# Second layer's attention on one core: who issues two kinds of loads, and how the query is made

## The chip, the cores and the metric

One Trainium2 chip; the kernel runs on one of its cores. The metric is the device time of one execution, in microseconds (us); lower is better. The 16 x 512 tokens of width 128 pass two layers, each an attention and a mixture of experts.

## The reference, cut to what matters

The change is in the attention of the second layer. Per head (16 of width 8, latents of 32):

```python
q_lat = q @ q2l_w.T + q2l_b
k_lat = k @ kv2l_w.T + kv2l_b
q_lat = q_lat * cos + _rotate_half(q_lat) * sin
k_lat = k_lat * cos + _rotate_half(k_lat) * sin
q_for_k = q_lat @ wqk_w.T + wqk_b
att = jnp.einsum('bhql,bhkl->bhqk', q_for_k, k_lat) * L ** (-0.5)
att = softmax(att over the keys up to the query's own)
```

`_rotate_half` swaps the two elements of each pair and negates one. A causal mask cuts the keys behind the query.

## The kernel before, in words

`attend_latent` (from line 1857 on) works in **units**: one unit is one batch element and one group of 4 heads, so 64 units, 4 to a batch. A unit has four **steps**, kb = 0 to 3, one for each block of 128 keys. Every engine runs its own program over the steps (`all_steps`), with offsets: in the steps of unit u, TensorE also makes the maxima of unit u+2 (`LEAD`), the latents of unit u+5, and once per batch the query and key projections of x of unit u+7; `with_v` runs two steps behind (`LAG`). A start of 28 steps fills this pipeline.

What happens in a unit, by engine:

- **TensorE**, `step` from line 2459 on. kb 0: `project_x` "q8" (once in four units), scores of heads 0 and 1 (L2361), `project` "z" (L2399, the query's latent of unit u+5), `turn_m` (L2444, a transpose of the row maxima of unit u+1), scores 2, `with_v` (L2433), scores 3, maxima (L2383 and L2386). kb 1: scores, maxima, `project` "ka" and "kb" (the key's latent, plain and turned), `project_x` "k8" (once in four units), `with_v`. kb 2: scores, maxima, `with_v`, the transposes of `turn_out` (L2456). kb 3: scores, two maxima products, `make_q`, a third maxima product, `with_v`, a fourth.
- **make_q** (L2419, L2420): the query is wqk^T (z cos) minus the turned wqk^T (z sin), two full float32 products of 128x512 that add up in a bank of PSUM. Every full float32 product of this shape has two records in the trace. "z", "ka" and "kb" are float32r products, one record each.
- **VectorE**: `mix_z` (L2276) multiplies the bank of "z" by cos and by sin, after adding the bias; `mix_k` (L2266) does so with the banks of "ka" and "kb"; `leave_m` (L2299, L2301) splits the transposed maxima in two rows; `largest` (L2247, L2252) takes the maxima. The four banks `ps_m` are one ring: each item's product waits until the bank's item four places earlier is drained. The places are worked out from `ORDER`.
- **ScalarE**, `step` from line 2187 on: the exponentials of the scores (`weigh`, L2173), four in kb 0, four in kb 1, two in kb 2, one in kb 3; the high parts of the key and the query (L2216, L2201); the copy of the attention's output `o` (L2222) as the last thing of kb 1; in kb 3 `leave_q` (L2185), and once per batch the high parts of x (L2209). Scores and query share a ring of three banks (`ps_s`), so each product there waits for the reading of the third before it: `make_q` waits for the first exponential of kb 2 of its own unit.
- **GpSimd**, `step` from line 2122 on: low parts (L2129, L2133, L2145), the key's sum (L2139), the causal cut (L2153), and in kb 1 and kb 2 one `scatter` each: two small copies and an indirect DMA (L2112, L2114, L2118).
- **SyncE** issues the DMAs in the order of its program: kb 0: two row loads (L2054), then `place`: 12 DMAs (L2041) that lay out the parts of unit u+3 as `qk`, which wait for the last scores of unit u-1. kb 1: two DMAs of the rows of maxima for unit u+1 (L2066), which wait for `leave_m`; three DMAs of the parts of x for unit u+6 (L2078), which "z" of that unit waits for. kb 2: the load of v (L2028). kb 3: once per batch the store (L2086).

Of the kernel before, what the change touches and what calls it, by code (L numbers as in the profile page):

```python
# [23 lines left out]
F32 = mybir.dt.float32  # L24
# [146 lines left out]
def load_constants(nc, layer, d, w):  # L171

    with ExitStack() as ctx:
# [40 lines left out]
        for s, x, lb in (("q", "cqb", "q2lbx"), ("k", "ckb", "kv2lbx")):  # L214
            def bias(eng, p, s=s, lb=lb):
# [4 lines left out]

        fold(P, P, [(t["rot"], w["wqk"])],
             lambda eng, p: [eng.tensor_scalar(w["wqkr"][:, :], p, -1.0, None, ALU.mult)])
        fold(P, P, [(t["kv2lrep"], t["l2orep"])],
# [14 lines left out]
        def latent_weights(dve):  # L238


            for i, (s, out) in enumerate((("q", "wzq"), ("k", "wzk"))):
                for part in range(2):
                    rows, plain = one_group(s, part)
                    dve.tensor_copy(w[out][rows, :], plain)
                rows, plain = one_group(s, 2)
                dve.tensor_copy(rest[rows, i, :], plain).then_inc(split, 1)
                dve.wait_ge(split, 2 * i + 1)
                dve.tensor_tensor(w[out][rows, :], plain, rest[rows, i, :], ALU.subtract).then_inc(split, 1)
            dve.wait_ge(split, 4)
            turned = w["wzr"][:, :].rearrange("p (j two) -> p j two", two=2)  # L250
            plain = w["wzk"][:, :].rearrange("p (j two) -> p j two", two=2)
            dve.tensor_scalar(turned[:, :, 0], plain[:, :, 1], -1.0, None, ALU.mult)
            dve.tensor_copy(turned[:, :, 1], plain[:, :, 0])

# [1602 lines left out]
def attend_latent(nc, L, w):  # L1857
# [18 lines left out]
    with ExitStack() as ctx:  # L1876
# [33 lines left out]
        x_hi, x_lo, x_in = S("x_hi"), S("x_lo"), [S(f"x_in{g}") for g in range(GROUPS)]  # L1910
        summed, q_hi, q_lo, k_hi, k_lo = S("summed"), S("q_hi"), S("q_lo"), S("k_hi"), S("k_lo")
        s_mm, exps, pv, o_copied, o_inv = S("s_mm"), S("exps"), S("pv"), S("o_copied"), S("o_inv")
# [53 lines left out]
        def m_items(qb):  # L1966

            return 1 if qb == 0 else 2 if qb == 1 else GH

        ORDER = [((7, "q8"), (5, "z"), (1, "turn"), (LEAD, 0)),  # L1970
                 ((LEAD, 0), (5, "ka"), (LEAD, 1), (5, "kb"), (7, "k8")),
# [50 lines left out]
        with nc.Block() as block:  # L2022
            @block.sync
            def _(sp):
# [19 lines left out]

                def step(b, offset):
                    _, g, kb, _, u = at(b, offset)
                    if kb == 0 and inside(u, UNITS):

                        if isinstance(u, int) and u == 0:
                            sp.wait_ge(rows_zero, 1)  # L2050
                        half = (GROUPS // 2) * at(b, offset)[0] + g // 2
                        wait(sp, row_out[g % 2], 32 * half)
                        for c in range(2):
                            sp.dma_start(tile_rows[:, g % 2, c, 0:P],  # L2054
                                         xn_view[bass.ds(u, 1)].rearrange("o p n -> (o p) n")
                                         ).then_inc(row_in[g % 2], 16)
# [3 lines left out]
                    if kb == 1 and inside(u + 1, UNITS):  # L2060
                        mg = unit_at(b, offset, 1)[1]

                        sp.wait_ge(drained, item(b, offset - 1, "turn")[0] + 1)
                        for part in range(2):
                            dst = q[mg][M_ROW + part:M_ROW + part + 1, :, :].bitcast(F32)
                            sp.dma_start(dst.rearrange("part h (t n) -> part (h t) n", n=P), mT[:, mg % 2, part, :]  # L2066
                                         ).then_inc(m_in[mg], 16)
                    if kb == 2 and inside(vu, UNITS):
                        load_v(vb, vg)
                    xb, xg, xu = unit_at(b, offset, 6)  # L2070
                    if kb == 1 and inside(xu, UNITS):
                        if inside(xu - GROUPS, UNITS):
                            carried(sp, (x_lo, 1), (x_lo, 2 * (xb + 1)),
                                    (filled, item(b, offset - 3 * TPB, "kb")[0] + 1))
                        else:
                            carried(sp, (x_lo, 1), (x_lo, 2 * (xb + 1)))
                        for i, chosen in enumerate(X_SLOTS):
                            sp.dma_start(x8[xg][i * X_ROWS:(i + 1) * X_ROWS].bitcast(F32),  # L2078
                                         x_parts[xg * X_ROWS:(xg + 1) * X_ROWS, chosen, :].bitcast(F32)
                                         ).then_inc(x_in[xg], 16)  # L2080
# [12 lines left out]
            def _(pool):  # L2093
# [28 lines left out]
                def step(b, offset):  # L2122
# [4 lines left out]
                    if kb == 1 and inside(fu, UNITS):  # L2127
                        pool.wait_ge(k_hi, fu + 1)
                        pool.tensor_tensor(parts[:, side, K_LO], k_sum[:, :], parts[:, side, K_HI], ALU.subtract  # L2129
                                           ).then_inc(k_lo, 1)  # L2130
                    if kb == 2 and inside(fu, UNITS):
                        pool.wait_ge(q_hi, fu + 1)
                        pool.tensor_tensor(parts[:, side, Q_LO], q_sum[:, :], parts[:, side, Q_HI], ALU.subtract  # L2133
                                           ).then_inc(q_lo, 1)
# [7 lines left out]
                    if kb == 0 and xg == 0 and inside(xu, UNITS):  # L2142
                        for i in range(2):
                            pool.wait_ge(x_hi, 2 * xb + i + 1)
                            pool.tensor_tensor(x_parts[:, X_LO[i], :], x_made[:, i, :], x_parts[:, X_HI[i], :],  # L2145
                                               ALU.subtract).then_inc(x_lo, 1)
                    if kb in (1, 2) and inside(u, UNITS):
                        scatter(nb, g, kb - 1)
                    if inside(n, STEPS):
# [12 lines left out]
            def _(act):  # L2162
# [24 lines left out]
                def step(b, offset):  # L2187
# [29 lines left out]
                    if kb == LAG - 1 and inside(u - 1, UNITS):  # L2217

                        act.wait_ge(pv, TPB * u)
                        if inside(u - 2, UNITS):  # L2220
                            act.wait_ge(filled, item(b, offset + 1 - TPB, "out")[0] + 1)
                        act.activation(o[:, :], ps_o[:, :], ACT.Copy).then_inc(o_copied, 1)  # L2222

                all_steps(act, step)

            @block.vector
            def _(dve):
# [40 lines left out]

                def mix_z(b, offset):
# [4 lines left out]
                    bank = drain(b, offset, "z")  # L2274
                    for i, angle in enumerate(("cos", "sin")):
                        ins = dve.scalar_tensor_tensor(z_mixed[:, i, :], bank[:, :], w["baq"][:, g:g + 1],  # L2276
                                                       w[angle][:, :], ALU.add, ALU.mult)
                    ins.then_inc(drained, 1)

# [39 lines left out]
                def step(b, offset):  # L2319
                    kb = at(b, offset)[2]  # L2320
                    if kb == 0:
                        leave_x(b, offset, 0, "q8")
                        mix_z(b, offset)
                        leave_m(b, offset)
# [15 lines left out]
            def _(pe):  # L2340
# [49 lines left out]
                def project(b, offset, j):  # L2390
# [6 lines left out]
                    bank = next_bank(b, offset, j)  # L2397
                    weights, i = {"z": ("wzq", 0), "ka": ("wzk", 1), "kb": ("wzr", 1)}[j]
                    pe.matmul(bank[:, :], w[weights][:, :], x8[g][:, i, :], start=True, stop=True  # L2399
# [11 lines left out]
                def make_q(b, offset):  # L2411

                    u = unit_at(b, offset, 5)[2]
                    if not inside(u, UNITS):
                        return
                    pe.wait_ge(drained, item(b, offset - 3, "z")[0] + 1)
                    number, r = s_item(b, offset, "q")
                    wait(pe, exps, number - S_BANKS + 1)
                    pe.matmul(ps_s[r][:, :], w["wqk"][:, :], z_mixed[:, 0, :], start=True, stop=False)  # L2419
                    pe.matmul(ps_s[r][:, :], w["wqkr"][:, :], z_mixed[:, 1, :], start=False, stop=True  # L2420
                              ).then_inc(s_mm, 1)

# [36 lines left out]
                def step(b, offset):  # L2459
# [6 lines left out]
                    if kb == 0:  # L2466
                        scores(b, offset, 1)
                        project(b, offset, "z")
                        turn_m(b, offset)
                        scores(b, offset, 2)  # L2470
# [29 lines left out]
def build(nc, d, out):  # L2500

    with ExitStack() as ctx:
        sb, _, _ = alloc(nc, ctx)
        w = {n: sb(n, [P, P]) for n in ("ident", "tri", "wv1", "wqk", "wqkr", "cprojT", "ones", "wcq", "wck")}
        for n in ("wzq", "wzk", "wzr"):
            w[n] = sb(n, [3 * GH * HD, P], F32R)
# [5 lines left out]
        for n in ("cos", "sin"):  # L2512
            w[n] = sb(n, [P, HEADS * LAT])
        for n in ("baq", "bak", "bbk"):
            w[n] = sb(n, [P, GROUPS])
# [118 lines left out]
```

## Time and profile before

| | us |
|---|---|
| median of 3 runs | 3093.47 (3092.59 to 3096.2) |
| the profiled execution | 3091.65 |
| its span, first to last instruction | 3089.8 |
| busy TensorE, matmul | 2686.0 (87%) |
| busy VectorE | 1944.0 (63%) |
| busy ScalarE | 1424.5 (46%) |
| busy GpSimd | 1114.0 (36%) |

The profile's times count from the span's start. Busy shares are means over stages with different limits, and instructions that issue DMAs are not counted as busy: an engine's queue can be full while the engine shows idle. In a row, what stands in brackets is the idle time of the engine ahead of the instruction, and what ended it. The rows of the timeline merge neighbours of one line; for those the end of the last is start plus duration.

### The profile page before, as it was taken

The page shows a single profiled execution, that of the slowest core. Times are in us where ns is not written, and L with a number is a line of the kernel's source. Part 1 is how long each engine was busy: PE and PEld are TensorE (multiplying, and loading weights), DVE is VectorE, ACT ScalarE, POOL GpSimd, SP SyncE. Part 2 cuts the span into 40 slices and gives each one's busy share as a digit, 9 for nine tenths or more (in the row PEclk, how much of TensorE's full clock was granted, in tenths as well). Part 3 has the DMA queues.
Part 4 walks back from the last instruction along what each step waited for, and adds up shares of the span by engine and source line. Part 5 has one row for each costly group of instructions (what it writes and reads, how often), then busy time and mean ns, then how long its engine had stood idle before and what let it go on. Part 6 is the DMA issues. An engine that isn't in the chain of part 4 may idle for free. (4 is left out here: it accounts for less than half of the span.)

```text
span 3089.8 us, 62503 instructions
## 1 busy us (share of the span) xinstructions
PE 2686.0 (87%) x15886; PEld 1836.9 (59%) x15886; DVE 1944.0 (63%) x4721; ACT 1424.5 (46%) x2253; POOL 1114.0 (36%) x1622
## 2 busy tenths in 40 slices
PE   3749999999999879999673899999999997999984
PEld 2525555555554469999561555555555555999974
DVE  3688888888888513322375777777777773333327
ACT  1316666666666512222361455556555554444431
POOL 1031111111111235540012566666676663555100
PEclk9869999999999979999755899999999999999996
DMA  6834444444444377662591777777777774777439
GB/s 225 269 80 71 72 72 68 72 71 74 70 68 71 59 264 212 210 204 70 149 308 46 174 171 176 170 177 174 172 174 174 175 172 127 231 229 227 124 97 279
DMA packets 518972, 465.58 MB, mean 151 GB/s; under 512 B 120336, under 2 KB 378224, under 8 KB 516592
## 3 DMA queue, kind: packets, MB, share of 16 engines
q1 hardware_dynamic: 473040, 396.42, 54.3%
q0 software_dynamic: 20000, 55.68, 5.1%
q10 hardware_dynamic: 25856, 12.59, 1.4%
q8 instruction: 33, 0.54, 0.1%
q14 instruction: 43, 0.35, 0.0%
HBM read 221.14 MB, written 115.41 MB: 109 GB/s over the span
## 5 line engine op out<-in xcount | busy, mean ns | idle before, releaser
L1539 DVE TENSOR_REDUCE d_maxima<-d_ps_m 128x1 f32<-128x512 f32 x1024 | 675.9, 687 | 106.9 <-PE d_ps_m L1612 96.5
L1504 ACT ACTIVATE d_probs<-d_ps_s 128x1024 f32<-128x1024 f32 x512 | 503.7, 1022 | 369.3 <-PE d_ps_s L1593 369.3
L2173 ACT ACTIVATE d_probs<-d_ps_s 128x512 f32<-128x512 f32 (+1 forms) x704 | 373.1, 561 | 244.8 <-PE d_ps_s L2361 243.4
L1612 PE MATMUL d_ps_m<-d_k,d_q 96*128 96x512 f32 x1024 | 397.6, 432 | 19.8 <-DVE d_ps_o L1520 19.3
L1018 PEld LDWEIGHTS c_ps_y<-c_down,c_hT 128*128 128x128 f32 x3328 | 405.1, 192 | 11.0
L1018 PE MATMUL c_ps_y<-c_down,c_hT 128*128 128x128 f32 x3328 | 405.7, 275 | 0.0
L1007 PE MATMUL c_ps_h<-c_xT,c_up 128*128 128x256 f32 x1664 | 401.0, 385 | 0.0
L2252 DVE CUSTOM_DVE_ANT_0 d_masked<-d_ps_m,mask 128x384 f32<-128x384 f32 (+1 forms) x512 | 302.7, 621 | 140.4 <-PE d_ps_m L2386 137.9
L1042 POOL DMA_INDIRECT routed<-c_y,c_tags x288 | 277.2, 963 | 287.8 <-DVE c_y L1117 213.6
L1472 POOL DMA_INDIRECT slots_in<-d_rows,d_index x128 | 124.0, 969 | 691.4 <-DMA d_rows<-xn 632.4
L1612 PEld LDWEIGHTS d_ps_m<-d_k,d_q 96*128 96x128 f32 x1024 | 196.0, 192 | 276.0 <-DVE d_maxima L1539 220.9
L1593 PE MATMUL d_ps_s<-d_q,d_k 98*128 98x512 f32 x1024 | 333.0, 407 | 0.0
L1007 PEld LDWEIGHTS c_ps_h<-c_xT,c_up 128*128 128x128 f32 x1664 | 304.9, 193 | 33.8
L1628 PE MATMUL d_ps_o<-d_probs,d_v 128*9 128x512 f32 x2048 | 267.7, 594 | 33.6 <-ACT d_o L1513 33.0
L2361 PE MATMUL d_ps_s<-d_qk 98*128 98x512 f32 (+3 forms) x1024 | 286.5, 352 | 5.2 <-ACT d_probs L2173 4.7
L2386 PE MATMUL d_ps_m<-d_qk 96*128 96x128 f32 (+3 forms) x1024 | 288.6, 364 | 0.5 <-DVE d_k_mixed L2266 0.2
L1070 ACT ACTIVATE c_hT<-c_ps_h,c_up 128x256 f32<-128x256 f32 x416 | 162.9, 474 | 226.7 <-PE c_ps_h L1007 226.7
L1065 ACT ACTIVATE c_hT<-c_ps_h 128x1024 f32<-128x1024 f32 x104 | 106.4, 1023 | 313.8 <-PE c_ps_h L1007 313.8
L2386 PEld LDWEIGHTS d_ps_m<-d_qk 96*128 96x128 f32 x1024 | 172.8, 192 | 126.6 <-DVE d_maxima L2252 58.7
L2153 POOL TENSOR_SCALAR_AFFINE_SELECT d_probs<-d_probs 128x512 f32<-128x512 f32 x256 | 162.8, 636 | 155.7 <-ACT d_probs L2173 151.5
L2361 PEld LDWEIGHTS d_ps_s<-d_qk 98*128 98x128 f32 x1024 | 171.5, 190 | 61.3 <-issue 35.3
L1593 PEld LDWEIGHTS d_ps_s<-d_q,d_k 98*128 98x128 f32 x1024 | 185.4, 191 | 37.8 <-ACT d_probs L1504 2.2
(291 smaller groups left out, 3474.9 us busy)
## 6 DMA issues: line engine op xcount, KB each, us to landing
d_qk<-d_parts SPq DMA_DIRECT2D x768, 128.0 KB
c_down<-in_down SPq DMA_DIRECT2D x152, 256.0 KB
d_x<-d_x_parts SPq DMA_DIRECT2D x192, 128.0 KB, 2.5
c_up<-in_up SPq DMA_DIRECT2D x76, 258.0 KB
c_up<-in_up SPq DMA_DIRECT2D x76, 256.0 KB
c_rows<-slots_in SPq DMA_DIRECT2D x144, 132.0 KB, 2.6
d_q<-q SPq DMA_DIRECT2D x128, 128.0 KB
d_rows<-xn SPq DMA_DIRECT2D x256, 64.0 KB, 2.6
```

The costliest lines, as they stand in the source:

```text
L1007: mm = pe.matmul(ps_h[s][:, j * SLOTS:(j + 1) * SLOTS], up[:, i, j * P:(j + 1) * P], xT[:, s, :], start=True, stop=True)
L1018: mm = pe.matmul(out, hT[:, s, j, a * P:(a + 1) * P], down[:, i, j, :], start=(j == 0), stop=(j == FB - 1))
L1042: pool.indirect_dma_start(L.routed, bass.IndirectOffsetOnAxis(ap=tags[:, i, a, 0:1].bitcast(I32), axis=0), y[:, i, a, :], None).then_inc(r ...
L1504: act.activation(probs[:, offset % PROBS, 2 * pair:2 * pair + 2, 0:wide], pair_scores(kb, pair), ACT.Exp, scale=L.scale).then_inc(exps, 1)
L1539: dve.tensor_reduce(maxima[:, h, qb:qb + 1], ps_m[r][:, :], AX.X, ALU.max).then_inc(drained, 1)
L1593: mm = pe.matmul(out_ps, k[g][0:M_ROW + 2, h, kb * P:(kb + 1) * P], q[g][0:M_ROW + 2, h, first(kb):SEQ], start=True, stop=True)
L1612: mm = pe.matmul(bank[:, 0:wide], q[g][0:M_ROW, h, qb * P:(qb + 1) * P], k[g][0:M_ROW, h, 0:wide], start=True, stop=True)
L1628: mm = pe.matmul(ps_o[32 * h:32 * h + VC, first(kb):SEQ], v[:, g, kb, h, :], probs[:, offset % PROBS, h, 0:SEQ - first(kb)], start=(kb == ...
L2173: act.activation(probs[kb][:, i * heads:(i + 1) * heads, :], ps_s[r][:, 0:heads * wide].rearrange("p (h n) -> p h n", h=heads), ACT.Exp, s ...
L2252: dve.tensor_tensor_reduce(masked_scores[:, item(b, offset, i)[1], 0:width(qb)], bank[:, 0:width(qb)], w["mask"][:, SEQ - width(qb):SEQ], ...
L2361: mm = pe.matmul(ps_s[r][:, j * wide:(j + 1) * wide], k[g][0:M_ROW + 2, h, kb * P:(kb + 1) * P], q[g][0:M_ROW + 2, h, first(kb):SEQ], star ...
L2386: mm = pe.matmul(bank[:, j * wide:(j + 1) * wide], q[g][0:M_ROW, h, qb * P:(qb + 1) * P], k[g][0:M_ROW, h, 0:wide], start=qb >= 2, stop=j ...
```

## The change

SyncE gives up the DMAs of the maxima's rows and of the parts of x; ScalarE issues them at the end of its kb 1, behind the copy of `o`. A third weight, `wrq` (the query's latent weights with each pair turned, like `wrk` for the key, which is the old `wzr`), gives the turned latent of the query: TensorE makes it by a product "zr" straight behind "z". VectorE multiplies "z" by cos and "zr" by sin, each with its own bias. GpSimd adds the two halves in kb 1, in front of the cut, and `make_q` is one product of the sum. GpSimd's scatters move from kb 1 and kb 2 to kb 0 and kb 2. In the set-up, the fold that made `wqkr` is replaced by a fold of a bias with 4 columns, and the turning is done for two weights.

```diff
-        fold(P, P, [(t["rot"], w["wqk"])],
-             lambda eng, p: [eng.tensor_scalar(w["wqkr"][:, :], p, -1.0, None, ALU.mult)])
+        fold(P, GROUPS, [(t["rot"], w["baq"])], copy_to(w["bbq"][:, :]))
...
-        ORDER = [((7, "q8"), (5, "z"), (1, "turn"), (LEAD, 0)),
+        ORDER = [((7, "q8"), (5, "z"), (5, "zr"), (1, "turn"), (LEAD, 0)),
...
@@ SyncE's step: the blocks of L2066 and L2078 under kb == 1 are taken out @@
@@ GpSimd's step @@
+                    if kb == 1 and inside(ku, UNITS):
+                        pool.wait_ge(drained, item(b, offset - 1, "zr")[0] + 1)
+                        pool.tensor_tensor(z_mixed[:, 0, :], z_mixed[:, 0, :], z_mixed[:, 1, :], ALU.add
+                                           ).then_inc(z_summed, 1)
...
-                    if kb in (1, 2) and inside(u, UNITS):
-                        scatter(nb, g, kb - 1)
+                    if kb in (0, 2) and inside(u, UNITS):
+                        scatter(nb, g, kb // 2)
...
@@ ScalarE's step, behind the copy of o @@
+                    if kb == 1 and inside(u + 1, UNITS):
+                        mg = unit_at(b, offset, 1)[1]
+                        act.wait_ge(drained, item(b, offset - 1, "turn")[0] + 1)
+                        for part in range(2):
+                            dst = q[mg][M_ROW + part:M_ROW + part + 1, :, :].bitcast(F32)
+                            act.dma_start(dst.rearrange("part h (t n) -> part (h t) n", n=P), mT[:, mg % 2, part, :]
+                                         ).then_inc(m_in[mg], 16)
+                    xb, xg, xu = unit_at(b, offset, 6)
+                    if kb == 1 and inside(xu, UNITS):
...
+                        for i, chosen in enumerate(X_SLOTS):
+                            act.dma_start(x8[xg][i * X_ROWS:(i + 1) * X_ROWS].bitcast(F32),
...
@@ VectorE's mix_z(b, offset, j) @@
-                    for i, angle in enumerate(("cos", "sin")):
-                        ins = dve.scalar_tensor_tensor(z_mixed[:, i, :], bank[:, :], w["baq"][:, g:g + 1],
-                                                       w[angle][:, :], ALU.add, ALU.mult)
-                    ins.then_inc(drained, 1)
+                    i, bias, angle = (0, "baq", "cos") if j == "z" else (1, "bbq", "sin")
+                    dve.scalar_tensor_tensor(z_mixed[:, i, :], bank[:, :], w[bias][:, g:g + 1], w[angle][:, :],
+                                             ALU.add, ALU.mult).then_inc(drained, 1)
...
@@ TensorE's make_q @@
-                    pe.wait_ge(drained, item(b, offset - 3, "z")[0] + 1)
+                    pe.wait_ge(z_summed, u + 1)
...
-                    pe.matmul(ps_s[r][:, :], w["wqk"][:, :], z_mixed[:, 0, :], start=True, stop=False)
-                    pe.matmul(ps_s[r][:, :], w["wqkr"][:, :], z_mixed[:, 1, :], start=False, stop=True
-                              ).then_inc(s_mm, 1)
+                    pe.matmul(ps_s[r][:, :], w["wqk"][:, :], z_mixed[:, 0, :], start=True, stop=True).then_inc(s_mm, 1)
...
@@ TensorE's step, kb == 0 @@
                         project(b, offset, "z")
+                        project(b, offset, "zr")
                         turn_m(b, offset)
```

## Rows read from the trace of the kernel before

**Rows 1.** Page, part 1: busy us, share of the span, instructions.

```profile
PE 2686.0 (87%) x15886; PEld 1836.9 (59%) x15886; DVE 1944.0 (63%) x4721; ACT 1424.5 (46%) x2253; POOL 1114.0 (36%) x1622
```

**Rows 2.** Windows, start and steady part: PE, PEld, DVE, ACT, POOL busy; clock; DMA share; GB/s.

```profile
1671.00:1726.40 55.40, 37.79 (x82) 18.99 (x81) 27.94 (x60) 9.52 (x17) 21.27 (x17) 0.65 0.57 130
1726.40:2521.40 795.00, 749.19 (x4607) 442.99 (x4606) 612.81 (x1589) 461.59 (x897) 536.97 (x778) 1.00 0.73 174
```

**Rows 3.** Timeline, the transposes of the maxima, one per unit: start, duration.

```profile
2100.30 0.27 PE L2444 MATMUL d_ps_m<-ident,d_maxima 128*16 128x128 f32 x1
...
2113.82 0.27 PE L2444 MATMUL d_ps_m<-ident,d_maxima 128*16 128x128 f32 x1
...
2155.27 0.28 PE L2444 MATMUL d_ps_m<-ident,d_maxima 128*16 128x128 f32 x1
```

**Rows 4.** Timeline, SyncE's queue over one unit.

```profile
2100.20 7.68 SPq L2041 DMA_DIRECT2D d_qk<-d_parts  x12
...
2107.99 1.20 SPq L2066 DMA_DIRECT2D d_qk<-d_mT  x2
...
2109.36 1.95 SPq L2078 DMA_DIRECT2D d_x<-d_x_parts  x3
...
2111.58 0.62 SPq L2028 DMA_DIRECT2D d_v<-v  x1
...
2112.91 0.83 SPq L2054 DMA_DIRECT2D d_rows<-xn  x2
```

**Rows 5.** Timeline, TensorE and VectorE from kb 3 into the next kb 0.

```profile
2108.49 0.67 PE L2386 MATMUL d_ps_m<-d_qk 96*128 96x512 f32 x2
2108.99 1.02 PE L2419 MATMUL d_ps_s<-d_z_mixed,wqk 128*128 128x512 f32 x2
2109.86 1.02 PE L2420 MATMUL d_ps_s<-d_z_mixed,wqkr 128*128 128x512 f32 x2
...
2112.14 0.64 PE L2361 MATMUL d_ps_s<-d_qk 98*128 98x512 f32 x2
2112.45 0.69 DVE L2252 CUSTOM_DVE_ANT_0 d_masked<-d_ps_m,mask 128x512 f32<-128x512 f32 x1 [0.49 <-PE d_ps_m L2386]
...
2113.49 0.49 PE L2399 MATMUL d_ps_m<-d_x,wzq 96*128 96x512 f32 x1 [0.71 <-DMA d_x<-d_x_parts]
...
2113.85 0.47 PE L2361 MATMUL d_ps_s<-d_qk 98*128 98x512 f32 x1
```

**Rows 6.** Tile view of `d_x`: idle time of its readers by releaser, us and times.

```profile
  DMA d_x<-d_x_parts: 69.7, 67
```

**Rows 7.** Timeline, ScalarE: the copy of `o` ends kb 1, two exponentials are kb 2.

```profile
2105.58 0.59 ACT L2222 ACTIVATE d_o<-d_ps_o 128x512 f32<-128x512 f32 x1
...
2106.05 1.09 ACT L2173 ACTIVATE d_probs<-d_ps_s 128x512 f32<-128x512 f32 x2
```

**Rows 8.** Source views, DMA issues, min/median/max ns: L1057 twice, L970 as the first.

```profile
L1057 ACTq DMA_DIRECT2D shared<-c_y x3: 458/472/475, 1462.2 to 1469.6; - x3
...
L970 SPq DMA_DIRECT2D c_rows<-xn x3: 373/373/379, 1462.2 to 1469.6; - x3
...
L1057 ACTq DMA_DIRECT2D shared<-c_y x3: 378/378/379, 2942.2 to 2949.6; - x3
```

**Rows 9.** Source view of L60, ScalarE's sequencer, 2105.0 to 2106.5.

```profile
L60 ACTq EVENT_SEMAPHORE  x1: 17/17/17, 2105.7 to 2105.7; - x1
```

**Rows 10.** Timeline, ScalarE in the one unit of four with x.

```profile
2141.15 1.15 ACT L2209 ACTIVATE d_x_parts<-d_x_made 128x512 fp32r<-128x512 f32 x2 [1.48 <-DMA d_x<-d_x_parts]
```

**Rows 11.** Timeline, GpSimd: an indirect DMA with the wait ahead, the key's sum.

```profile
2109.57 0.99 POOL L2118 DMA_INDIRECT slots_in<-d_rows,d_index  x1 [0.87 <-ACT d_probs L2173]
...
2111.18 1.28 POOL L2139 TENSOR_TENSOR d_k_sum<-d_k_mixed 128x512 f32<-128x512 f32 x1
```

**Rows 12.** Timeline, the start: SyncE's first placing, and the "z" behind it.

```profile
1692.08 7.63 SPq L2041 DMA_DIRECT2D d_qk<-d_parts  x12
...
1703.46 0.79 PE L2399 MATMUL d_ps_m<-d_x,wzq 96*128 96x512 f32 x1 [6.21 <-DMA d_x<-d_x_parts]
```

More of the change, by code:

```diff
@@ L249, in latent_weights @@
             dve.wait_ge(split, 4)
[L250 to L253, printed above, removed]
+            for s in "qk":
+                turned = w["wr" + s][:, :].rearrange("p (j two) -> p j two", two=2)
+                plain = w["wz" + s][:, :].rearrange("p (j two) -> p j two", two=2)
+                dve.tensor_scalar(turned[:, :, 0], plain[:, :, 1], -1.0, None, ALU.mult)
+                dve.tensor_copy(turned[:, :, 1], plain[:, :, 0])
         with nc.Block() as block:
@@ L1910, in attend_latent @@
         x_hi, x_lo, x_in = S("x_hi"), S("x_lo"), [S(f"x_in{g}") for g in range(GROUPS)]
[L1911 removed]
+        z_summed, summed, q_hi, q_lo, k_hi, k_lo = S("z_summed"), S("summed"), S("q_hi"), S("q_lo"), S("k_hi"), S("k_lo")
         s_mm, exps, pv, o_copied, o_inv = S("s_mm"), S("exps"), S("pv"), S("o_copied"), S("o_inv")
@@ L2059, in step @@
                         place(b, offset)
[L2060 to L2067, printed above, removed]
                     if kb == 2 and inside(vu, UNITS):
                         load_v(vb, vg)
[L2070 to L2080, printed above, removed]
                     if kb == 3:
@@ L2222, in step @@
                         act.activation(o[:, :], ps_o[:, :], ACT.Copy).then_inc(o_copied, 1)
+                    if kb == 1 and inside(u + 1, UNITS):
[7 more added lines that the diff above has]
+                    if kb == 1 and inside(xu, UNITS):
+                        if inside(xu - GROUPS, UNITS):
+                            carried(act, (x_lo, 1), (x_lo, 2 * (xb + 1)),
+                                    (filled, item(b, offset - 3 * TPB, "kb")[0] + 1))
+                        else:
+                            carried(act, (x_lo, 1), (x_lo, 2 * (xb + 1)))
+                        for i, chosen in enumerate(X_SLOTS):
+                            act.dma_start(x8[xg][i * X_ROWS:(i + 1) * X_ROWS].bitcast(F32),
+                                         x_parts[xg * X_ROWS:(xg + 1) * X_ROWS, chosen, :].bitcast(F32)
+                                         ).then_inc(x_in[xg], 16)
                 all_steps(act, step)
@@ L2267, in mix_k, with mix_z @@
                                              ALU.add, ALU.mult).then_inc(drained, 1)
-                def mix_z(b, offset):
+                def mix_z(b, offset, j):
                     _, g, u = unit_at(b, offset, 5)
@@ L2273, in mix_z @@
                         return
-                    bank = drain(b, offset, "z")
-                    for i, angle in enumerate(("cos", "sin")):
-                        ins = dve.scalar_tensor_tensor(z_mixed[:, i, :], bank[:, :], w["baq"][:, g:g + 1],
-                                                       w[angle][:, :], ALU.add, ALU.mult)
-                    ins.then_inc(drained, 1)
+                    bank = drain(b, offset, j)
+                    i, bias, angle = (0, "baq", "cos") if j == "z" else (1, "bbq", "sin")
+                    dve.scalar_tensor_tensor(z_mixed[:, i, :], bank[:, :], w[bias][:, g:g + 1], w[angle][:, :],
+                                             ALU.add, ALU.mult).then_inc(drained, 1)
                 def leave_x(b, offset, i, j):
@@ L2322, in step @@
                         leave_x(b, offset, 0, "q8")
-                        mix_z(b, offset)
+                        mix_z(b, offset, "z")
+                        mix_z(b, offset, "zr")
                         leave_m(b, offset)
@@ L2397, in project @@
                     bank = next_bank(b, offset, j)
-                    weights, i = {"z": ("wzq", 0), "ka": ("wzk", 1), "kb": ("wzr", 1)}[j]
+                    weights, i = {"z": ("wzq", 0), "zr": ("wrq", 0), "ka": ("wzk", 1), "kb": ("wrk", 1)}[j]
                     pe.matmul(bank[:, :], w[weights][:, :], x8[g][:, i, :], start=True, stop=True
@@ L2503, in build @@
         sb, _, _ = alloc(nc, ctx)
-        w = {n: sb(n, [P, P]) for n in ("ident", "tri", "wv1", "wqk", "wqkr", "cprojT", "ones", "wcq", "wck")}
-        for n in ("wzq", "wzk", "wzr"):
+        w = {n: sb(n, [P, P]) for n in ("ident", "tri", "wv1", "wqk", "cprojT", "ones", "wcq", "wck")}
+        for n in ("wzq", "wzk", "wrq", "wrk"):
             w[n] = sb(n, [3 * GH * HD, P], F32R)
@@ L2513, in build @@
             w[n] = sb(n, [P, HEADS * LAT])
-        for n in ("baq", "bak", "bbk"):
+        for n in ("baq", "bak", "bbq", "bbk"):
             w[n] = sb(n, [P, GROUPS])
```

## The prediction, made before the changed kernel ran

> **What bounds the kernel now.** I read the page's busy shares first [rows 1]: TensorE is highest at 87%, but that is a mean over stages. The windows of the changed stage [rows 2] say more: in the steady part TensorE has matmul records in 749.19 of 795.00 us at a granted clock of 1.00, which is the level of 2.4 GHz, and no other engine is above 77%. So the unit there goes at TensorE's pace, and what counts is work and waits on TensorE. The timeline gives the pace [rows 3]: one unit takes 13.52 us (2100.30 to 2113.82), four take 54.97 (2100.30 to 2155.27). Four plain units would be 54.08; the extra 0.89 is what the once-per-batch work on x costs.
>
> Where TensorE waits is seen at the turn from kb 3 to kb 0 [rows 5]. The two scores of kb 0 end at 2112.78 (2112.14 + 0.64), "z" starts at 2113.49, idle 0.71, released by the DMA of x; the third scores start at 2113.85. All 64 units have this wait: readers of `d_x` idle 69.7 us for it [rows 6]. The DMA is late because SyncE's queue is nearly full [rows 4]: 7.68 + 1.20 + 1.95 + 0.62 + 0.83 = 12.28 of 13.52 us, and the three x DMAs are issued behind the twelve of `place`, until 2111.31.
>
> **The change, part by part,** for a plain unit.
>
> *One float32 product less in make_q.* The first records of the two products start 0.87 apart [rows 5]; TensorE is free for them at 2109.16 (2108.49 + 0.67) and loses nothing else there. The third maxima product, `with_v` and the fourth stand behind them. Gain 0.87.
>
> *The wait for x goes, "zr" comes.* "z" and "zr" are float32r products of 512 columns. One lasts 0.49, and two such scores 0.64 together [rows 5], so the pair, started at 2112.78, ends by about 2113.4 and lets what follows begin some 0.2 before that. What is late next is the last maximum: VectorE's starts at 2112.45 and lasts 0.69, so 2113.14, and `turn_m` needs it. The transpose then goes at about 2113.25 and the third scores at 2113.40 in place of 2113.85. Gain 0.45; "zr" is hidden by the wait for the maximum, and would cost some 0.2 without it (0.64 for two less 0.49 for one, and up to 0.49).
>
> *Five issues on ScalarE.* This is the price. Before, the first exponential of kb 2 starts 0.47 after the copy of `o` [rows 7] (2105.58, 2106.05), and `make_q` waits in the ring for it with 2.5 us to spare. Now five DMAs stand between. ScalarE issued none of these shapes, so I bound them: its own issues of another shape take 0.378 alone [rows 8], SyncE took 1.20 for two and 1.95 for three [rows 4]. For the shape that both issued, the two agree (0.378 and 0.373) [rows 8], so the shape sets the price and I take SyncE's: 1.20 + 1.95 + 0.17 between = 3.32. ScalarE's sequencer works on under a running copy (its semaphore record at 2105.7 lies inside the copy of 2105.58 to 2106.17) [rows 7, 9], so I let the first issue start at 2105.70. Issues end at 2109.02, the exponential starts at 2109.12 and, at half of 1.09, ends at 2109.67. With 0.24 for the semaphore and the weights, make_q's product starts at 2109.91, 0.75 later than TensorE could. It ends at 2110.78, where two products ended at 2110.90.
>
> So of the 0.87 only 0.12 is left; with 0.45, a plain unit gains 0.57: 12.95 us.
>
> *The x units.* The float32 products of x cost two times 0.87 per batch, but before, the first hid in the wait for x and the second let SyncE catch up, so that all of it showed as 0.89. Now ScalarE's stretch comes later by all of it: 1.74. ScalarE's high parts of x (1.15) waited 1.48 for the last x DMA [rows 10]; that landing now comes before they are due, and some 0.2 of the 1.15 stays visible. Batch: -4 x 0.57 + (1.94 - 0.89) = -1.23 us.
>
> *Contention of issues.* Where SyncE and ScalarE issued at the same instant, ScalarE's took 0.472 in place of 0.378 [rows 8], 0.09 more. `place` waits for the last scores of kb 3, about 2108.6, and SyncE will by then be idle, so it meets one x issue per unit: +0.09 x 4 = +0.36 per batch.
>
> The Trainium skill ("Perfetto Trace Analysis", DMA Instruction — HWDGE (DVE, Sync)) has it that the sequencers share one descriptor generator, locked for one issue at a time, and that the wait for it lies inside the recorded duration. By that rule whole issues would queue; the 0.09 above is far less than the 0.373 that ran beside it, so the trace shows at most a small part of it.
>
> *What else is added or moved, and its cover.* GpSimd: 536.97 of 795.00 us busy [rows 2] is 9.3 per unit, and two waits of 0.87 ahead of the indirect DMAs [rows 11] make it 11.0; the sum of z adds 1.28 [rows 11], 12.3 of about 13.1. It fits, with under 1 us to spare; the sum is ready some 3 us before make_q. Were GpSimd to fall behind, each unit would cost up to that 1.28. The scatter moved to kb 0 needs its rows then; SyncE, at 9.13 us per unit, issues them a unit's tail ahead. If it did not, GpSimd would wait out a landing there, in front of the cut of kb 0, and `with_v` two steps later has that slack. The maxima's rows are issued earlier than before and hide. VectorE has the same two multiplications; its ring gets one item more, whose bank (the second maximum of kb 3) is long drained. SyncE's `place` loses nothing it waited behind. The set-up's exchange of folds is nil, within 1 us.
>
> *Start and end.* At the start SyncE's queue is the bound: "z" idles 6.21 us for x DMAs issued behind the 7.63 of the first `place` [rows 12]. Two such turns lose 1.9 each of queue and part of that wait; bounds 0 and -8, I take -5. The last units issue only the maxima's rows, with no make_q to hold up: 0 to +1.
>
> **Sum.** 14.5 batches' worth of full units: 14.5 x (-1.23 + 0.36) = -12.6; start -5, end +0.5: -17. From the profiled 3091.65 this is 3074.6; the median 3093.47 lies 1.8 higher, so 3076.5. I forecast 3076. No change means within 0.2% of the median (3087.3 to 3099.7), about what a measurement here can tell.
>
> **Rivals.**
>
> *A. ScalarE's issues are as cheap as its own rows,* 0.38 each. Then five take 2.07, the exponential ends before 2108.7, and TensorE never waits: 0.87 + 0.45 = 1.32 per unit, batch -5.28 + 1.05 = -4.2, in all -61 - 5: 3027. For: these are the only rows of ScalarE [rows 8]. Against: SyncE pays 0.37 for that shape too, and 0.60 and more for these. GpSimd's 12.3 would then nearly bind. Chance 0.12.
>
> *B. The stretch on ScalarE is longer and the kernel slower.* Place: between the copy of `o` and the first exponential of kb 2, in front of make_q, and with it all that TensorE has queued behind. If the first issue waits until the copy has ended (2106.17), 0.47 more per unit: batch -0.87 + 1.88 = +1.0, in all +14.6 - 4.5: 3104. It decides from 0.22 us more per unit than I count, since 4 x 0.22 takes up the 0.87. For: no row shows a DMA issued under a running activation. Against: the sequencer's record inside the copy [rows 7, 9]. Chance 0.17.
>
> *C. Issues of the two queues exclude each other,* so that one x issue per unit waits out one of `place`, 7.68 / 12 = 0.64 [rows 4]: 0.55 more than counted, batch +1.3, in all +19 - 4.5: 3108. For: both queues now issue in kb 3. Against: 0.09 in the rows. Chance 0.11. This is the skill's rule above taken whole.
>
> *D. Nothing measurable,* as half of B's price comes in, or the gain at kb 0 is taken by the maxima: 3087 to 3100. Chance 0.15.
>
> *My forecast,* 3062 to 3087: 0.45. Faster by over 0.2% is this and A, 0.57; same 0.15; slower 0.28. Range: it must reach B and C, 3108, and part of the way to A, as issues a little cheaper than SyncE's give 0.1 us x 5 x 58 units = 29 us each: 3042.
>
> The Trainium skill ("DMA: Bandwidth & Descriptors", Issuing engines are not separate DMA queues) says that issuing from several engines only saves the sequencer's issue time, usually small beside the transfer. By it the move would be worth nothing by itself; here the queue's 12.28 of 13.52 us says that the issue time is what is late.
>
> **What would show it.** Right: "z" has no DMA wait; SyncE's queue ends its unit by 9.2 us; ScalarE shows 3.3 us of issues behind L2222, its exponentials of kb 2 start near 3.5 us behind the copy; make_q's weights wait about 0.7 us for ScalarE; a plain unit takes 12.9 to 13.1. Wrong: issues well under 0.6 or over 0.7; the first issue at the end of the copy; TensorE waiting for GpSimd's sum or cut; a unit not bound by ScalarE at make_q at all.

## The result, and the profile after

The changed kernel takes 3063.31 us (median of 4 runs, 3062.79 to 3063.36); the kernel before took 3093.03 beside it (4 runs, 3091.51 to 3096.2). The ratio is 0.9902, with a 95% interval of 0.9885 to 0.9919: 29.7 us less, where 17 were forecast. The range and the side held, the size was short. The ratios below leave out two single executions far above all others of their kernel, one of e5's ten (6461.43) and one of the kernel before beside it (3559.62).

The page of the changed kernel [rows 1 before]: TensorE has 35 us less of records, GpSimd 78 more (64 instructions more, the sums of z).

```profile
PE 2650.9 (87%) x15822; PEld 1815.2 (59%) x15822; DVE 1942.8 (63%) x4723; ACT 1429.7 (47%) x2253; POOL 1192.2 (39%) x1686
```

The windows [rows 2], in the same columns. TensorE's share in the steady part is 94%, as before (749.19 of 795.00): the stage only became shorter.

```profile
1671.00:1726.40 55.40, 34.74 (x79) 18.52 (x80) 28.77 (x63) 10.22 (x17) 27.81 (x25) 0.65 0.63 139
1726.40:2495.00 768.60, 722.97 (x4535) 424.92 (x4534) 606.97 (x1580) 464.23 (x893) 604.30 (x830) 1.00 0.77 179
```

The transposes of the maxima [rows 3], one per unit. Two plain units take 12.92 and 12.94, the one with q8 13.84, the one with k8 13.76.

```profile
2101.37 0.27 PE L2446 MATMUL d_ps_m<-ident,d_maxima 128*16 128x128 f32 x1
2115.21 0.28 PE L2446 MATMUL d_ps_m<-ident,d_maxima 128*16 128x128 f32 x1
2128.97 0.27 PE L2446 MATMUL d_ps_m<-ident,d_maxima 128*16 128x128 f32 x1
2141.89 0.27 PE L2446 MATMUL d_ps_m<-ident,d_maxima 128*16 128x128 f32 x1
2154.83 0.27 PE L2446 MATMUL d_ps_m<-ident,d_maxima 128*16 128x128 f32 x1
```

The timeline of one unit, ScalarE's stretch and what TensorE has at its end [rows 5, 7]. "ACTq" rows are issues by ScalarE's queue.

```profile
2106.57 0.58 ACTq L2214 DMA_DIRECT2D d_qk<-d_mT  x1
2106.70 0.59 ACT L2207 ACTIVATE d_o<-d_ps_o 128x512 f32<-128x512 f32 x1
2107.18 0.61 ACTq L2214 DMA_DIRECT2D d_qk<-d_mT  x1
...
2107.99 1.96 ACTq L2224 DMA_DIRECT2D d_x<-d_x_parts  x3
...
2109.62 0.68 PE L2390 MATMUL d_ps_m<-d_qk 96*128 96x512 f32 x2
2110.14 1.57 ACT L2158 ACTIVATE d_probs<-d_ps_s 128x512 f32<-128x512 f32 x3 [2.84 <-PE d_ps_m L2390]
2110.78 0.30 PEld L2423 LDWEIGHTS d_ps_s<-d_z_mixed,wqk 128*128 128x128 f32 x2 [0.92 <-ACT d_probs L2158]
2110.78 1.12 PE L2423 MATMUL d_ps_s<-d_z_mixed,wqk 128*128 128x512 f32 x2 [0.49 <-ACT d_probs L2158]
```

How to read it: ScalarE's exponential is shown as released, after 2.84 us, by a product in `d_ps_m`, a bank that it does not read. What fills the idle time are the five issues above it, which are not counted as busy (two rows of one issue each, one row of three). They end at 2109.95, and the exponential starts at 2110.14, 3.44 behind the copy's start. TensorE then waits for that exponential before `make_q`, which is now one product (two records, 1.12 together).

"z" waits for no DMA in the steady part: the tile view of `d_x` has 20.7 us in 4 waits, all at the start, for 69.7 in 67 [rows 6]. SyncE's queue [rows 4] has gaps now, and `place` starts when ScalarE's issues of that unit are over:

```profile
2120.79 0.62 SPq L2028 DMA_DIRECT2D d_v<-v  x1
...
2121.24 0.58 ACTq L2214 DMA_DIRECT2D d_qk<-d_mT  x1
...
2121.69 0.89 SPq L2054 DMA_DIRECT2D d_rows<-xn  x2
...
2121.85 0.61 ACTq L2214 DMA_DIRECT2D d_qk<-d_mT  x1
...
2122.64 1.97 ACTq L2224 DMA_DIRECT2D d_x<-d_x_parts  x3
...
2124.55 7.68 SPq L2041 DMA_DIRECT2D d_qk<-d_parts  x12
```

### The profile page after: what moved, and what is told of

It is laid out like the page before. It is cut to its first block and busy times, and to the rows that moved or that the text cites. A ratio compares the mean times of both kernels' runs of the same rounds, so it can differ in the third digit from the quotient of the medians.

```text
span 3061.5 us, 62739 instructions
## 1 busy us (share of the span) xinstructions
PE 2650.9 (87%) x15822; PEld 1815.2 (59%) x15822; DVE 1942.8 (63%) x4723; ACT 1429.7 (47%) x2253; POOL 1192.2 (39%) x1686
## 5 line engine op out<-in xcount | busy, mean ns | idle before, releaser
L2435 PE MATMUL d_ps_o<-d_probs,d_v 128*9 128x512 f32 (+3 forms) x2048 | 185.8, 435 | 17.0 <-ACT d_o L2207 16.9
```

## The experiments

All eleven are of this stage. "Period" is the mean time of a batch over 12 batches of the steady part, by the transposes of the maxima (units 8 to 56); it was 54.98 us before and is 53.48 in the changed kernel. It is read from the one profiled execution of a kernel, the time is the median of all. A plain unit is one without the once-per-batch work on x. The edits are shown against the changed kernel, but for the first.

### The move alone, and the query alone

*e1.* The kernel before, with the two blocks of DMAs (L2066, L2078) moved to ScalarE and nothing else:

```diff
@@ before: SyncE's step, kb == 1 @@
-    sp.wait_ge(drained, ...); two sp.dma_start of the rows of maxima
-    three sp.dma_start of the parts of x
@@ before: ScalarE's step, behind the copy of o @@
+    the same blocks, act.wait_ge and act.dma_start
```

> The kernel before with nothing changed but the five DMAs, which ScalarE issues at the end of its kb 1. Theory (ScalarE's stretch in front of make_q sets the pace): in the changed kernel make_q's first product starts 4.1 us behind the copy of o; with two products behind it the unit is 0.4 to 0.6 longer there and 0.45 shorter at kb 0, about 13.6 for a plain unit, and the x products show in full (0.9 per batch): 3098 to 3112 us. Rival (SyncE's queue was the bound, and relieving it is the gain): no slower than the changed kernel by more than a few us, 3060 to 3075.

Measured: 3108.92 beside 3092.26, ratio 1.0052 (1.0036 to 1.0069); period 56.46. The timeline shows the stretch as in the changed kernel, and behind it both products of the query, 0.97 from one to the next:

```profile
2112.86 0.58 ACTq L2210 DMA_DIRECT2D d_qk<-d_mT  x1
2113.00 0.59 ACT L2203 ACTIVATE d_o<-d_ps_o 128x512 f32<-128x512 f32 x1
...
2114.26 1.96 ACTq L2220 DMA_DIRECT2D d_x<-d_x_parts  x3
...
2116.40 1.57 ACT L2154 ACTIVATE d_probs<-d_ps_s 128x512 f32<-128x512 f32 x3 [2.81 <-PE d_ps_m L2386]
...
2117.05 1.12 PE L2419 MATMUL d_ps_s<-d_z_mixed,wqk 128*128 128x512 f32 x2 [0.46 <-ACT d_probs L2154]
...
2118.02 1.02 PE L2420 MATMUL d_ps_s<-d_z_mixed,wqkr 128*128 128x512 f32 x2
```

The move alone makes the kernel slower: it takes the wait for x away and puts a dearer one in front of `make_q`.

*e2.* The changed kernel with all five DMAs back in SyncE's kb 1:

```diff
@@ SyncE's step, kb == 1: the two blocks of L2066 and L2078 are back @@
+    two sp.dma_start of the rows of maxima, three of the parts of x
@@ ScalarE's step, behind the copy of o @@
-    the same blocks
```

> The changed kernel with the five DMAs back on SyncE, so only the query and the scatters are changed. Theory: TensorE has 0.87 less in kb 3, but SyncE's queue has 12.28 us of issues and about 1.2 of register work between them in 13.5, so the wait for x at 'z' grows by what make_q gives back: 3082 to 3093 us. Rival (TensorE alone set the pace before): the product's 0.87 in 58 units comes out in full, 3035 to 3050.

Measured: 3098.75 (3093.98 to 3104.97), ratio 1.0018 (1.0008 to 1.0028); period 55.64, in the slowest of the ten executions. TensorE has 0.87 less to do in `make_q`, and there is no gain. SyncE's queue says why:

```profile
2103.69 7.67 SPq L2041 DMA_DIRECT2D d_qk<-d_parts  x12
...
2111.48 1.20 SPq L2066 DMA_DIRECT2D d_qk<-d_mT  x2
...
2112.85 1.96 SPq L2078 DMA_DIRECT2D d_x<-d_x_parts  x3
...
2115.08 0.62 SPq L2028 DMA_DIRECT2D d_v<-v  x1
...
2116.40 0.83 SPq L2054 DMA_DIRECT2D d_rows<-xn  x2
...
2117.53 7.67 SPq L2041 DMA_DIRECT2D d_qk<-d_parts  x12
```

From one `place` to the next are 13.84 us, of which 12.28 are issues and the rest the short gaps between them. A part of what TensorE saved shows as a longer wait for x: 82.5 us in the tile view of `d_x`, where it was 69.7 [rows 6].

This was slower than expected (3082 to 3093). Two things in the trace bear on it. GpSimd waits for the rows that SyncE loads, 50.8 us in 19 waits of the steady part. And TensorE's granted clock, 1.00 throughout the 12 batches before and in the changed kernel, falls here. Two batches, from the transpose of unit 28 and of unit 32; the clock is the third figure from the end:

```profile
2102.92:2160.77 57.85, 54.86 (x315) 33.23 (x316) 41.62 (x108) 31.84 (x61) 41.45 (x58) 0.88 0.71 165
2160.77:2215.43 54.66, 49.82 (x318) 29.66 (x316) 42.70 (x112) 32.87 (x64) 43.10 (x60) 1.00 0.76 175
```

In the first the clock is at the lower of its two levels, 1.2 GHz, from 2117.2 to 2130.8, behind TensorE's longest wait for x of that batch:

```profile
2117.22 0.79 PE L2403 MATMUL d_ps_m<-d_x,wzq 96*128 96x512 f32 x1 [1.76 <-DMA d_x<-d_x_parts]
```

The three batches with a clock of 0.88 take 57.7 to 57.8, the five at 1.00 take 54.5 to 54.9, as the kernel before or a little less. What e2 loses in this trace, it loses where the clock is low. Nor is it this execution alone: the mean clock of the ten is 0.917 to 0.926, that of the changed kernel's four 0.931 to 0.935. The scatter was the suspect for what brings it there. So:

*e9.* The same, with the first scatter back in kb 1.

```diff
@@ e2, GpSimd's step @@
-                    if kb in (0, 2) and inside(u, UNITS):
-                        scatter(nb, g, kb // 2)
+                    if kb in (1, 2) and inside(u, UNITS):
+                        scatter(nb, g, kb - 1)
```

> The query-only kernel (five DMAs on SyncE) with the first scatter back in kb 1 too, so that the new query is all that differs from the kernel before. Theory: SyncE's queue sets 13.7 us per unit, and the scatter in kb 0 had made it worse by waiting for rows that this queue brings late: 3083 to 3093 us. Rival (the scatter plays no part): 3096 to 3101, as the query-only kernel.

Measured: 3092.45, ratio 0.9999 (0.9989 to 1.0009); period 54.78. GpSimd's wait for the rows is gone. The query alone is worth nothing; the other 6 us of e2 came with the scatter moved ahead of a late SyncE. The granted clock of the 12 batches is 0.95 in e2 and 0.97 here, so a part of the dips stays; how the scatter deepens them is not shown.

The queue explains why nothing is gained. In the kernel before, the next `place` follows the row loads of [rows 4], which end at 2113.74, by 0.29:

```profile
2114.03 7.70 SPq L2041 DMA_DIRECT2D d_qk<-d_parts  x12
```

So it does in all 48 units, by 0.27 to 0.30, and in e9 by 0.26 to 0.30; in the changed kernel it is up to 2.72, a wait. Per batch the issues of the queue add up to 46.9 us before and 47.0 in e9, the gaps between them to 8.0 in both. The queue shows no wait, so work taken off TensorE does not shorten it.

*e6.* The changed kernel with the first scatter back in kb 1 (the same two lines as e9).

> The changed kernel with GpSimd's first scatter back in kb 1. Theory (GpSimd has under 1 us to spare and its order matters): with k's low part, the sum and the scatter ahead of it the cut of kb 1 comes 2.1 us later, close to with_v's need, and q's low part after it, close to leave_q: 0 to 0.5 us more per unit, 3063 to 3092. Rival (the move of the scatter carries the gain, GpSimd is the bound without it): over 3092.

Measured: 3070.55, ratio 0.9922 (0.9904 to 0.9939), as expected; period 53.64. With SyncE's queue relieved, the early scatter is worth at most a few us, and the intervals of the two kernels overlap: 0.16 per batch in the period.

### What each issue on ScalarE costs

*e5.* The third DMA of x is cut in two halves, so ScalarE issues six with the same bytes:

```diff
-                        for i, chosen in enumerate(X_SLOTS):
+                        for i, chosen in enumerate(X_SLOTS[:2]):
...
+                        for half in range(2):
+                            act.dma_start(x8[xg][2 * X_ROWS:3 * X_ROWS, half, :].bitcast(F32),
+                                         x_parts[xg * X_ROWS:(xg + 1) * X_ROWS, 2 * half, :].bitcast(F32)
+                                         ).then_inc(x_in[xg], 16)
```

> The changed kernel with the third x DMA split in two by its slots, so ScalarE issues six DMAs for the same bytes. Theory: make_q waits for the stretch on ScalarE in full, so every unit that makes a query gets longer by what the stretch gets longer (0.1 us if a half costs 0.37, 0.6 if a half costs as much as the whole), 58 units: 3069 to 3098 us. Rival (the wait at make_q has slack behind it, or another engine sets the pace): within 3 us of 3063 however long the stretch.

Measured: 3099.09 beside 3094.25, ratio 1.0011 (1.0001 to 1.0022); period 55.91. That is 1 us above the range expected.

```profile
2113.60 0.54 ACTq L2214 DMA_DIRECT2D d_qk<-d_mT  x1
2113.74 0.59 ACT L2207 ACTIVATE d_o<-d_ps_o 128x512 f32<-128x512 f32 x1
...
2114.96 1.31 ACTq L2224 DMA_DIRECT2D d_x<-d_x_parts  x2
...
2116.30 1.26 ACTq L2228 DMA_DIRECT2D d_x<-d_x_parts  x2
...
2117.74 1.57 ACT L2158 ACTIVATE d_probs<-d_ps_s 128x512 f32<-128x512 f32 x3 [3.41 <-PE d_ps_m L2394]
```

A half costs as much to issue as a whole. The exponential starts 4.00 behind the copy's start in place of 3.44, 0.56 more, and a plain unit takes 13.55 in place of 12.92, 0.63 more. This shows directly that the stretch on ScalarE bounds the changed kernel: one more issue per unit, one issue more in the unit's time.

*e3 and e4.* Take part of the stretch away: the three DMAs of x back on SyncE (e3), or the two of the maxima (e4).

```diff
@@ e3: SyncE's step, kb == 1 @@
+    three sp.dma_start of the parts of x
@@ e3: ScalarE's step @@
-    the same block
@@ e4: likewise with the two DMAs of the rows of maxima @@
```

> The changed kernel with the three x DMAs back on SyncE; the two of the maxima stay on ScalarE. Theory: ScalarE's stretch falls by 2.0 us, below what TensorE takes to reach make_q, so the wait of make_q for the exponential goes; SyncE has 11.1 us of issues and 1.1 of register work. Plain unit 12.2 to 12.6, 3025 to 3048 us. Rival (GpSimd, at 12.3 us of work in the unit, is the next bound at once): plain unit 12.8 or more, 3055 to 3065, with TensorE waiting for the cut of kb 1 (L2138).

> The changed kernel with the two DMAs of the maxima's rows back on SyncE; the three of x stay on ScalarE. Theory: ScalarE's stretch falls by 1.2 to 1.3 us, more than the 0.9 that make_q waits, so that wait goes; plain unit 12.2 to 12.5, 3020 to 3042 us, no DMA wait at 'z'. Rival (GpSimd the next bound): 3055 to 3065.

Measured: e3 3024.13, ratio 0.9779 (0.9763 to 0.9795), period 50.54, 1 us below the range expected; e4 3025.61, ratio 0.978 (0.9764 to 0.9797), period 50.53. The plain unit takes 12.2 in both, though the stretch is 1.2 long in e3 and 1.9 in e4: what binds there no longer is ScalarE. The fullest engine is TensorE, 97% busy in e3's window (728.40 of 748.60) [rows 2]; no run takes work off it there, so that it binds is read from this and not shown:

```profile
1726.40:2475.00 748.60, 728.40 (x4638) 440.99 (x4640) 617.43 (x1624) 481.48 (x913) 619.07 (x851) 1.00 0.82 189
```

*e8.* All five stay on ScalarE, but the two of the maxima go behind kb 2's exponentials:

```diff
@@ ScalarE's step: the block of the maxima's rows now stands below that of x @@
-                    if kb == 1 and inside(u + 1, UNITS):
+                    if kb == 2 and inside(u + 1, UNITS):
...
-                        act.wait_ge(drained, item(b, offset - 1, "turn")[0] + 1)
+                        act.wait_ge(drained, item(b, offset - 2, "turn")[0] + 1)
```

> The changed kernel with all five DMAs on ScalarE, but the two of the maxima's rows moved behind the exponentials of kb 2. Theory (not the number of issues counts but what stands ahead of the first exponential of kb 2): 2.0 us of issues there end before TensorE needs it, as with the kernel that has the maxima on SyncE: plain unit 12.2, 3020 to 3032 us. Rival (the load of five issues on ScalarE is what costs, or the rows of maxima come too late for the first scores of kb 0): 3040 or more.

Measured: 3024.03, ratio 0.9777 (0.9761 to 0.9793); period 50.48, plain unit 12.18.

```profile
2134.70 0.66 ACTq L2216 DMA_DIRECT2D d_x<-d_x_parts  x1
2134.74 0.59 ACT L2207 ACTIVATE d_o<-d_ps_o 128x512 f32<-128x512 f32 x1
2135.39 1.27 ACTq L2216 DMA_DIRECT2D d_x<-d_x_parts  x2
2136.85 0.60 ACT L2158 ACTIVATE d_probs<-d_ps_s 128x512 f32<-128x512 f32 x1 [1.52 <-PE d_ps_o L2435]
2137.09 0.57 ACTq L2225 DMA_DIRECT2D d_qk<-d_mT  x1
2137.34 0.59 ACT L2158 ACTIVATE d_probs<-d_ps_s 128x512 f32<-128x512 f32 x1
2137.69 0.61 ACTq L2225 DMA_DIRECT2D d_qk<-d_mT  x1
2138.16 1.02 PE L2423 MATMUL d_ps_s<-d_z_mixed,wqk 128*128 128x512 f32 x2
```

The exponential that `make_q` needs comes 2.11 behind the copy, the product has no wait, and the same five issues cost the unit nothing. Where on ScalarE two of them stand is worth 39 us.

*e11.* The same kernel again in five rounds, since it is the best version.

> The kernel with the maxima's DMAs behind the exponentials of kb 2 a second time, in five rounds, for its interval: 3019 to 3028 us, a ratio of 0.976 to 0.979 to the kernel before.

Measured: 3029.04, ratio 0.9781 (0.9766 to 0.9795); period 50.48. The time is just above what was expected, the ratio within it. It is faster than both kernels: 2.2% below before, and the interval lies wholly below the changed kernel's.

### How near GpSimd is

*e7 and e10.* A second pass of the same size on GpSimd behind the sum of z (a multiplication by ones, so the values stay), in the changed kernel (e7) and in e8 (e10):

```diff
-                        pool.tensor_tensor(z_mixed[:, 0, :], z_mixed[:, 0, :], z_mixed[:, 1, :], ALU.add
+                        pool.tensor_tensor(z_mixed[:, 1, :], z_mixed[:, 0, :], z_mixed[:, 1, :], ALU.add
+                                           ).then_inc(minus_one, 1)
+                        pool.wait_ge(minus_one, GROUPS + ku + 1)
+                        pool.tensor_tensor(z_mixed[:, 0, :].rearrange("p (t n) -> p t n", n=P),
+                                           z_mixed[:, 1, :].rearrange("p (t n) -> p t n", n=P),
+                                           w["ones"][:, :].unsqueeze(1).to_broadcast([P, TPB, P]), ALU.mult
                                            ).then_inc(z_summed, 1)
```

> The changed kernel with a second pass of GpSimd over the summed query latent (times one), some 1.3 us more in each unit, same result. GpSimd has about 49 us of work in a batch of 53.5. Theory (GpSimd was close to the bound, but not it): its work becomes 54.5 per batch and it takes over: 1 to 2.5 us per batch more, 3075 to 3098 us. Rival (GpSimd has real room, its waits can take the pass): under 3070. Rival (GpSimd was the bound already): the full 1.3 in each unit, 3135 or more.

> The kernel with the maxima's DMAs behind the exponentials (batch 50.48 us, 3024 us) with the same second pass of GpSimd. Theory: GpSimd's 54.5 us per batch sets the pace whatever ScalarE does, so it ends where the changed kernel with the second pass ends, within 10 us of it. Rival (the pass only adds to a chain in which ScalarE or TensorE still counts): it stays 30 to 40 us faster than the changed kernel with the second pass.

Measured: e7 3088.06 beside 3094.3, ratio 0.9981 (0.9969 to 0.9993), period 54.74; e10 3091.37, ratio 0.999 (0.9981 to 0.9999), period 54.72. Two kernels that lay 3.0 us per batch apart now have one period. The source view of the added pass, and the windows of e7 and e10:

```profile
L2117 POOL TENSOR_TENSOR d_z_mixed<-d_z_mixed,ones x64: 1261/1278/1292, 1685.8 to 2530.8; 128x512 f32<-128x512 f32 x64
```

```profile
1726.40:2475.00 748.60, 691.72 (x4317) 405.55 (x4315) 578.58 (x1509) 441.79 (x850) 644.41 (x843) 1.00 0.76 175
```

```profile
1726.40:2475.00 748.60, 698.46 (x4306) 414.50 (x4309) 580.10 (x1514) 447.18 (x849) 643.33 (x845) 0.98 0.76 176
```

GpSimd in e7: 644.41 / 748.60 x 54.74 = 47.1 us busy per batch, and eight waits of 0.87 ahead of the indirect DMAs [rows 11] make 54.1 of 54.7. The rest are gaps of under 0.1 us, so it is full. The changed kernel without the pass stands at 604.30 / 768.60 x 53.48 + 7.0 = 49.0: by this 4.4 us per batch to spare, and e8 1.5, small gaps left out.

## Why the prediction was near, and where it missed

**The mechanism of the changed kernel held.** The wait for x went; five issues on ScalarE came; their end sets `make_q`; nearly all of the product's 0.87 is spent there. Plain unit: 12.95 forecast, 12.92 measured. The start of the exponential behind the copy: about 3.5 forecast, 3.44 measured. The wait of `make_q`'s weights: about 0.7 forecast, 0.92 measured. At kb 0 the third scores were to start 0.62 behind the end of the two before (2113.40 less 2112.78), and do in the median of each of the four units of a batch; before it was 1.07 in the unit read. e1 and e5 show the price from both sides, e8 shows it gone.

**The reading of what bounds before was wrong.** "So the unit there goes at TensorE's pace" is the step that failed. e9 takes a product of 0.87 out of `make_q`, adds "zr", and changes nothing in the time: the unit went at the pace of SyncE's queue, with its fixed gaps, and TensorE waited for x. The later steps used the queue rightly (the 0.45 at kb 0), so the sum did not suffer. Neither edit gives anything alone (e1 +0.5%, e9 0), and both together give 1%. They fail alone for different reasons: the query, because the queue stays full; the move, because its five issues stand in front of a `make_q` of two products. The move alone with the issues placed as in e8 was not run. By e8's 50.48 and the 35 us of TensorE's records that the query saved over 16 batches, 2.2 each, it would have a period of about 52.7, an estimate, well below 54.98; so it is open whether the query was needed for a gain.

**The issues' price held.** SyncE's prices for the shapes were taken, 0.60 and 0.65 with the gaps between. ScalarE's medians are 0.602 for a row of maxima and 0.632 for a part of x, SyncE's 0.589 and 0.624: the shape sets the price and not the engine, and rival A is out. Its time, 3027, is what e3, e4 and e8 reach by taking the stretch off the path.

**The first issue comes earlier than assumed.** It was let start 0.12 behind the copy's start; it starts 0.13 ahead of it (2106.57 for 2106.70). Rival B, the issue waiting for the copy's end, is the wrong way round. Of the 0.25 gained 0.10 is left at the exponential (3.44 for 3.54), since the issues take 3.38 from first start to last end, for 3.32, and the exponential follows 0.19 behind, for 0.10. Rival D, nothing measurable, is outside the interval too.

**Contention was sized at +0.36 per batch and is nothing.** The step that failed is that `place` would start 0.4 before ScalarE's issues end and meet one of them in each unit. SyncE is idle by then, as was said, but the last scores, which `place` waits for, come later: it starts 0.05 before ScalarE's last x issue ends (2124.55, where that ends at 2124.61) in two units of four, and 0.7 and 2.4 to 2.5 behind it in the others.

Nor would a meeting have cost much. Other issues do meet: ScalarE's second row of maxima (2121.85 to 2122.46) lies wholly beside SyncE's two row loads (2121.69 to 2122.58) and takes 0.61, as it does alone. Of the 96 issues of maxima rows in 12 batches, 84 run at least 0.1 us beside one of SyncE's, with a median of 0.583; the 12 alone have 0.613. In e4 all 144 of x do so, with a median of 0.619. So rival C is out: no issue waits out one of the other queue. The Trainium skill ("Perfetto Trace Analysis", DMA Instruction — HWDGE (DVE, Sync)) describes a lock on the descriptor generator for one issue at a time, for the queues of VectorE and SyncE; between ScalarE and SyncE these durations show no such waiting.

**x.** Visible per batch: 1.80 (0.93 for q8, 0.85 for k8, 0.02 for the high parts) for 1.94 forecast. The 0.2 for ScalarE's high parts of x did not come; they have no wait for the DMA now and find room.

**So the batch gained 1.50 for 0.87 forecast.** Of the 0.63, 0.36 is contention, 0.14 x, and 0.13 the plain part of four units.

**Start and end.** From the first product on x to unit 8 it is 154.93 before and 149.85 after, -5.1; from unit 56 to 63, 88.42 and 84.23, -4.2; together -9.3. The forecast had for the same stretches what is left of its 14.5 batches beside these 12, 2.5 x (-0.87), with -5 for the start and +0.5 for the end: -6.7. Two terms missed. The end was to cost 0.5 and gives 1.6 more than its units' share (1.75 x 1.50 = 2.6). The start's -5 was too much: two batches' steady gain is 3.0 of the 5.1, so 2.1 is its own. Why the end gains more than its units explain was not tried.

**The sum.** Measured -29.7 for -17: 12 steady batches give 12 x 1.50 = 18.0 where 10.4 were forecast (7.6 more), start and end 2.6 more, and 2.4 lie outside these stretches, 1.4 of them in the difference between the medians and the profiled spans (3089.8 - 3061.5 = 28.3). The lower end of the range, 3042, does not follow from its working, as 3076 less 29 is 3047; 3063 lies above both.

**GpSimd.** Forecast at 12.3 us per unit with under 1 to spare; it is 12.25 of 13.37. The forecast that falling behind would cost "up to that 1.28" per unit is what e7 does in part: 1.26 per batch for 5.1 added, as some 4 of it fit.

**The move and the queue.** The Trainium skill ("DMA: Bandwidth & Descriptors", Issuing engines are not separate DMA queues) says that a second issuing engine saves only the sequencer's time for an issue, usually small. That it saves only this agrees with e1, where the move by itself made the kernel slower, as the issues cost ScalarE what they had cost SyncE. One issue is small beside its transfer here too, 0.62 beside a median of 2.5 us from issue to landing for a part of x. Their sum is not: 20 issues of 0.6 us fill the queue in a unit of 13.7, and where two of them stand on ScalarE is the 39 us between e8 and the changed kernel.

## What to carry to other kernels

Add up the DMA issues of each queue per iteration beside the busy time of the engines; a queue that is full bounds the kernel though its engine shows idle. Before moving issues to a computing engine, look what its next instruction is and who waits for it: put them behind the instruction that the critical engine needs, not in front. When an edit takes work off the busiest engine and gives nothing, look for a queue whose gaps are the same in every round: it is the bound, and the edit can pay once it is relieved. When the trace of a slower variant shows a fallen clock, look at the wait ahead of it before explaining the rest.

## What was not expected of the hardware

An issue on ScalarE started 0.13 us before the activation that stands ahead of it in the program (2106.57 and 2106.70; 0.14 in e1 and e5, 0.04 in e8), and that activation lasts 0.59 as before [rows 7]. The five issues cost their time to the activation behind them, and none to the one ahead.

TensorE's clock fell in the steady part of e2 and e9 alone among the kernels without GpSimd's second pass: in e2 seven times, for 3.4 to 13.7 us, each time around a wait for x of 1.5 to 1.8 us at "z". In the kernel before the same wait was 0.71 in the unit shown, and the clock stayed at 1.00.

Issue time went by the DMA, not by its bytes: in e5 two wholes took 1.31 and two halves 1.26, so a split costs a whole issue more. And it hardly depended on which of the two engines issued (0.602 and 0.632 on ScalarE; 0.589 and 0.624 on SyncE in the kernels that had them there).
